# A four-layer graph network on eight cores: a later load of the head weights, one add moved from GpSimd to VectorE, and zero products on TensorE between the first steps

## The diff under test

The load of the head weights is issued after ScalarE's first activation instead of as its first instruction. For the two graphs of stream 0 VectorE adds eps, behind the variance; GpSimd only raises to the power. TensorE runs 2 zero products behind the transposes of graph 0 and 4 behind the projection of graph 1. They write a row of the score bank that nothing has filled yet; the 11 zero products of the start write there too.

```diff
     WARM_UPS = 11
+    FILLERS = (2, 4)
...
                 inv_std = rstd[s][:, g:g + 1]
-                pool.wait_ge(s_var[0], nth("variance0", q))
-                nc.gpsimd.tensor_tensor(inv_std, meanvar[s][:, g, 1:2], eps[:, 0:1], ALU.add).then_inc(s_veps[0], 1)
-                pool.wait_ge(s_veps[0], nth("scale0", q))
+                pool.wait_ge(s_veps[0], nth("variance0", q))
                 nc.gpsimd.tensor_tensor(inv_std, inv_std, minus_half[:, 0:1], ALU.pow).then_inc(s_rstd[0], 1)
...
         def _(act):
+            act.wait_ge(s_zeros, 1)
+            nc.scalar.activation(warm[:], zeros[:, 0:1], ACT.Exp).then_inc(s_warm, 1)
+
+            act.wait_ge(s_warm, 1)
             act.dma_start(Wp_sb[:], w_heads).then_inc(s_w_heads, 16)
-            act.wait_ge(s_zeros, 1)
-            nc.scalar.activation(warm[:], zeros[:, 0:1], ACT.Exp)
...
+            def variance_first(q):
+
+                s, g = divmod(q, PAIR)
+                if s == 0:
+                    row_variance(0)(q)
+                    dve.wait_ge(s_var[0], nth("variance0", q))
+                    nc.vector.tensor_scalar(rstd[s][:, g:g + 1], meanvar[s][:, g, 1:2], EPS, None,
+                                            ALU.add).then_inc(s_veps[0], 1)
+                else:
+                    row_variance(0)(q)
...
-            walk(dict(stats0=stats0, variance0=row_variance(0), normalise0=normalise0, relu0_lo=relu0_lo,
+            walk(dict(stats0=stats0, variance0=variance_first, normalise0=normalise0, relu0_lo=relu0_lo,
...
             pe.wait_ge(s_zeros, 1)
-            for _ in range(WARM_UPS):
-                mm(score_ps[:, 0, 0:P], zeros[:], zeros[:])
+            def fill(n):
+                for _ in range(n):
+                    mm(spare[LAST][:, 0:P], zeros[:], zeros[:])
+
+            fill(WARM_UPS)
             pe.wait_ge(s_ident, 1)
...
             def transpose0_first(g):
...
                 last.then_inc(s_first_ps, 1)
+                if g == 0:
+                    fill(FILLERS[0])
...
             def project_first(g):
...
                 last.then_inc(s_proj_first, 1)
+                if g == PAIR - 1:
+                    fill(FILLERS[1])
```

More of the change, by code:

```diff
@@ L248, in build @@
         s_cut_hi, s_cut_lo = (sems(n, 2) for n in ("s_cut_hi", "s_cut_lo"))
-        s_shift = sem("s_shift")
+        s_shift, s_warm = sem("s_shift"), sem("s_warm")
         s_hT_ps, s_hT_hi, s_hT_lo = (sems(n, 3) for n in ("s_hT_ps", "s_hT_hi", "s_hT_lo"))
```

## What the kernel has to compute

```python
def layernorm(x): return (x - mean(x)) / sqrt(var(x) + 1e-5)      # over the 256 features

h = relu(layernorm(x)); x = x + heads(h)       # 8 heads of 32: Xp = h @ Wp + bp; Xc = Xp @ C.T
                                               # relu(tanh(adj * (Xc @ Xp.T)) @ Xp)
h = relu(layernorm(x)); x = x + gcn(h)         # L @ (h @ W + b), L = D^-1/2 (adj + I) D^-1/2
h = relu(layernorm(x)); x = x + attention(h)   # softmax of masked leaky_relu logits, elu
h = relu(layernorm(x)); x = x + convs(h)       # three times adj @ (x @ W) + b, relu between them
```

## Where the time went without the edit

| quantity | value |
| --- | --- |
| time, median of 3 (lowest to highest) | 93.94 us (93.68 to 95.19) |
| profiled execution: its own time, span of its slowest core | 94.69 us, 92.9 us |
| spans of cores 0, 2, 3, 4, 5, 6 | 92.2, 90.4, 92.0, 92.3, 90.5, 90.2 us |
| busy share of the slowest core: PE, DVE, ACT, POOL | 94%, 74%, 70%, 55% |
| chain that ended last: PE, DVE, issue, POOL, DMA | 56%, 22%, 5%, 5%, 5% |
| heads' weights: size, issue to landing | 256 KB, 4.4 us |
| granted TensorE clock of the slowest core from 0 to 20 us | 1.00 in every microsecond |

### Profiler output for the unedited kernel

The page is one execution under the profiler, slowest core; times in us unless marked ns, Lnnn a source line. Parts: engine busy times, 40 slices in busy tenths (PEclk is TensorE's granted clock), DMA queues, the critical chain, the costliest instruction groups (busy, mean ns, idle before and its releaser), DMA issues.

```text
span 92.9 us, 2259 instructions; the slowest of 8 cores (89.9 to 92.9 us)
## 1 busy us (share of the span) xinstructions
PE 86.9 (94%) x778; PEld 77.6 (84%) x778; DVE 68.5 (74%) x208; ACT 65.2 (70%) x177; POOL 50.8 (55%) x122
## 2 busy tenths in 40 slices
PE   5968989999999999989999999998999999999970
PEld 5946979997978889658998988888999899999850
DVE  0068929994999999999997999999999650531260
ACT  5105055479999999977699999979877486845410
POOL 3043602409992189998887778986818978000000
PEclk9999999999999999999999999999999999999998
DMA  0798999910000000000000000000000030000135
GB/s 4 221 263 251 292 240 264 303 33 0 0 7 4 0 11 0 0 4 0 0 7 0 0 0 0 0 4 7 0 0 0 0 113 11 0 0 0 64 105 169
DMA packets 6155, 5.52 MB, mean 59 GB/s; under 512 B 640, under 2 KB 5376, under 8 KB 6144
## 3 DMA queue, kind: packets, MB, share of 16 engines
q1 hardware_dynamic: 6000, 5.12, 19.1%
q10 hardware_dynamic: 144, 0.26, 1.0%
HBM read 4.33 MB, written 1.05 MB: 58 GB/s over the span
## 4 chain that ended last, share of the span: by engine, by line
PE 56%; DVE 22%; issue 5%; POOL 5%; DMA 5%; ACT 4%; DVEq 0%; POOLq 0%; ACTq 0%
PE bank L755 30%; PE score_ps L755 21%; DVE scores_sb L658 5%; DMA x_in<-x 5%; DVE xn L629 3%; DVE x_res L668 2%; DVE a_products L589 2%; DVE u L678 2%; DVE x_res L684 1%; DVE hT_r_lo L643 1%; DVE x_out L737 1%; POOL rstd L365 1%; ACT wh L520 1%; PE score_ps L813 1%; PE bank L813 1%
## 5 line engine op out<-in xcount | busy, mean ns | idle before, releaser
L658 DVE TENSOR_TENSOR scores_sb<-score_ps,adjT 128x1024 f32<-128x1024 f32 x8 | 9.5, 1216 | 1.4 <-PE score_ps L755 1.4
L382 POOL TENSOR_TENSOR rstd<-rstd,minus_half 128x1 f32<-128x1 f32 x16 | 9.0, 563 | 1.3
L509 ACT ACTIVATE scores_sb<-scores_sb 128x1024 f32<-128x1024 f32 x8 | 8.5, 1075 | 0.0
L475 ACT ACTIVATE squared<-xn 128x256 f32<-128x256 f32 x16 | 6.9, 431 | 1.1 <-DVE xn L629 1.0
L629 DVE TENSOR_SCALAR xn<-x_res,sums 128x256 f32<-128x256 f32 x16 | 7.0, 446 | 0.1
L596 DVE BATCH_NORM_STATS2 stats<-x_in 128x6 f32<-128x256 f32 x8 | 3.1, 413 | 5.3 <-DMA x_in<-x 5.3
L493 ACT ACTIVATE uT<-bank,columns_sb 128x256 f32<-128x256 f32 x8 | 3.4, 474 | 5.0 <-PE bank L755 5.0
L434 POOL TENSOR_TENSOR x_res<-x_res,b_sb 128x256 f32<-128x256 f32 x8 | 5.7, 734 | 0.8 <-ACT xn L482 0.8
L482 ACT ACTIVATE xn<-x_res,shift,rstd 128x256 f32<-128x256 f32 x8 | 4.8, 603 | 1.7 <-POOL shift L396 1.7
L755 PE MATMUL score_ps<-zeros 128*128 128x128 f32 x22 | 5.1, 428 | 1.0 <-POOL zeros L341 1.0
L379 POOL TENSOR_SCALAR rstd<-squares 128x1 f32<-128x1 f32 x16 | 3.4, 212 | 4.7 <-ACT squared L475 3.4
(11 more groups left out here) (183 smaller groups left out, 340.5 us busy)
## 6 DMA issues: line engine op xcount, KB each, us to landing
out_x<-x_out SPq DMA_DIRECT2D x8, 128.0 KB, 1.7
x_in<-x SPq DMA_DIRECT2D x3, 256.0 KB, 5.4
W_sb<-w_conv SPq DMA_DIRECT2D x3, 256.0 KB, 6.6
adjT<-adj_t SPq DMA_DIRECT2D x4, 128.0 KB, 6.0
adj_in<-adj SPq DMA_DIRECT2D x4, 128.0 KB, 5.5
Wp_sb<-w_heads ACTq DMA_DIRECT2D x1, 256.0 KB, 4.4
x_in<-x SPq DMA_DIRECT2D x2, 128.0 KB, 4.5
Wg_sb<-w_gcn SPq DMA_DIRECT2D x1, 256.0 KB, 5.2
```

The costliest lines, as they stand in the source:

```text
L382: nc.gpsimd.tensor_tensor(inv_std, inv_std, minus_half[:, 0:1], ALU.pow).then_inc(s_rstd[l], 1)
L475: nc.scalar.activation(squared[s][:, g, :], xn[s][:, g, :], ACT.Square, scale=1.0 / D, accum_out=squares[s][:, g:g + 1]).then_inc(s_square ...
L509: nc.scalar.activation(t, t, ACT.Tanh).then_inc(s_tanh[i], 1)
L658: nc.vector.tensor_tensor(scores_sb[s % SCORE_BUFFERS][:, part(i, HALF), :].rearrange("p r (c n) -> p (r c) n", n=PN), score_ps[:, part(i, ...
```

## Measured

The edit cost 1.9% of the run time.

The changed kernel takes 95.63 us (median; 95.37 to 96.16) against 93.81 us of the kernel before: 1.0186 times as long, 95% interval 1.0146 to 1.0226. It is slower, by 1.9%; whether by more than 2% the interval leaves open. The ratios and their intervals compare only executions in the faster of the chip's two states, while a median is over all executions, so a ratio need not be the quotient of two medians.

What follows compares the result with a forecast made beforehand. The prediction took the first stream's chain up to uT as the bound, with the weights as new limit: uT at 9.75 + 80.7 + 0.3 = 90.7 us of span, plus 1.0 gives 91.8 us, range 90.6 to 93.3.

Steps and rivals of the forecast that it cites:

- the landing of the weights: Head weights, issued behind the activation ending at 2.64 us, take 4.4 us as before: landed at 7.1, busier cores about 7.7.
- the clock: First projection on TensorE: fillers bridge the gap, so all cores should run at the higher level, 1.96 us of projection.
- the four zero products: Fillers on TensorE behind the projection of graph 1: may hold up the next transposes by 0.3 us.
- 1.0 us between span and time: From the slowest core's span to the median time: 1.0 us added, taking 90.7 to 91.8 us.
- The first graph's x landed earlier: Start of stream 0: without the weights' 256 KB in front, x should land well ahead of 4.99 us.
- The add on VectorE: Adding eps on VectorE in stream 0's normalisation: saves perhaps 0.1 to 0.2 us more.
- strongest counter-case: Loads of x delay weights beyond 8.5 us, TensorE idles, one core projects in 3.71 us; time stays 93.5 us.
- The rule of one for one: From uT's start cores run alike, 80.6 and 80.7 us to the end: a microsecond at the start is one at the end.

## Review

### Why the prediction was wrong

**The main cause.** The forecast was 91.8 us, the measured time 95.63. The change puts the head weights' load behind ScalarE's first activation. It is issued 1.5 us later (2.25 instead of 0.72 us) and, behind the loads of x, takes 5.8 to 6.9 us to land instead of 3.3 to 5.0. So the weights land at 8.05 to 9.2 us, and TensorE, ready by about 6 to 7.5 us, idles 0.9 to 2.4 us on every core. On one or more cores of each execution compared the mean granted clock is under 0.99; in the profiled one it falls to half on core 7. With the later load alone the kernel took 95.34 us, 1.0176 times the kernel before; with all of the change but this load 93.32 us, 0.9918 times.

**The step that failed: the landing of the weights.** The prediction took the 4.4 us that the load needed when it was issued first, and added them to the new issue, for a landing at 7.1 to 7.7 us. The issue came even sooner than forecast (2.25 instead of 2.64 us); it was the 4.4 us that did not hold. The time from issue to landing changed with what was issued ahead of the load: where the same load was issued third in SyncE's line, 0.62 us sooner but ahead of the pairs of x, it landed at 5.0 to 6.5 us (that changes the queue as well as the order, and the two were not separated). From 2.25 to 9.18 us the slowest core moved 1.44 MB, of which the weights' 0.26 MB are 18%, but not evenly. The view of its DMA queues (packets, MB, share of the 16 DMA engines' time; q10 is ScalarE's queue, which holds the weights alone, q1 SyncE's), from 2.25 to 4.25, from 4.25 to 6.5 and from 6.5 to 9.18 us:

```profile
q1 hardware_dynamic: 376, 0.35, 87.4%
...
q1 hardware_dynamic: 322, 0.28, 53.6%
q10 hardware_dynamic: 117, 0.22, 45.8%
...
q1 hardware_dynamic: 829, 0.54, 74.4%
q10 hardware_dynamic: 27, 0.04, 5.9%
```

For 2.0 us no packet of the weights moved, then 117 of 144 did in 2.25 us, and the last 27 took until 9.18 us. On this core of the kernel before none moved for 1.9 us after the issue either, and then all 144 did between 2.6 and 4.8 us. So on this core the extra 2.5 us lie almost wholly in the last 27 packets. Why these came so late is open, and it differs by core: on core 0 it was the first packets that came slowly (10 of 144 from 4.0 to 5.5 us).

The Trainium skill, "DMA: Bandwidth & Descriptors", section "Queues, rings and completion order", says that each DMA engine takes turns between the queues that have work, a packet at a time. By that rule a load that has its queue to itself beside one other would get about half while both have work (an estimate from the Trainium skill's rule). The trace agrees from 4.25 to 6.5 us, with 45.8% of the DMA engines' time for the weights beside 53.6%; the rule does not give the 2.0 us ahead of the first packet or the last 27 packets.

**The step that followed from it: the clock.** The prediction had the projection run at the higher level on all cores, since x would land sooner and the added zero products would bridge the gaps. The gap that was there before, between the zero products at the start and the first transposes, did shrink (on core 7 from 1.17 to 0.53 us); a new one opened behind the transposes. Nine of 40 cores in the executions compared had a mean granted clock under 0.99, at least one in each execution, and these cores ended at 93.7 us in the median against 91.9 for the others. In the kernel before such cores were 27 of 160, in 14 of 20 executions, at 91.9 against 90.9. The slowest core of its profile, whose projection of 3.71 us the prediction put down to a gap, is not one of these: its mean was 0.996, and all 22 records of its zero products and all 16 of its projection took 421 ns or more, against 275 ns at the higher level. It had not risen yet; cores 0, 3 and 4 began their transposes at the higher level and fell to 0.50 between 7 and 12 us. So the prediction put two cases under one cause, and the count by the mean clock holds only the second. With six more zero products in the wait, and the weights late all the same (5.0 to 7.0 us after their issue), no core of 80 had a mean under 0.99, all eight cores of the profiled execution projected in 1.95 to 2.16 us, and the kernel took 94.26 us, 1.0061 times the kernel before. So of the loss of 1.86%, about 1.25 points (0.7 to 1.8, taking both intervals together) came back with the clock held up; what remains is the wait and what else the change added, not separated further.

The Trainium skill, "TensorE: Matmul & The Clock Gate", section "What's actually happening", has it that "the default state is throttled, and activity releases the throttle". The trace agrees: on core 7 of the changed kernel the records of the zero products at the start take 421 ns in the median, and the shortest, like those at 5.9 us, 275 ns.

**The term that was mis-sized: the four zero products.** The prediction gave them 0.3 us of delay. On a core at the higher level they take 1.06 us from first start to last end, and the second stream's transposes start 0.9 us after the first of them; there uT came 80.9 to 81.4 us ahead of the end, against 80.7 to 81.0 on such cores before, so the term was right. On the core at the lower level they took 1.92 us, and uT came 82.2 us ahead of the end: about 1.5 us. Without them, weights late, the kernel took 94.78 us, 1.0061 times the kernel before, so taking them out also gave back about two thirds of the loss (the two shares overlap). They cost this only behind late weights: with the weights' load put back as the first instruction the kernel took 93.32 us with them (0.9918 times the kernel before, 0.9885 to 0.9951) and 93.85 us without (0.9984, 0.9933 to 1.0035), so no cost shows there.

**The sum, term by term, on the slowest core.** (uT is the projection's result, which ScalarE writes with the bias added.) Predicted 90.7 us of span, measured 94.1. Weights 1.5 us later than the 7.7 us allowed for (9.2), projection 2.56 instead of 1.96 us (2.15 also on the cores at the higher level), time from the start of uT to the end 82.2 instead of 81.0 us: 1.5 + 0.6 + 1.2 = 3.3 of the 3.4 us.

**A slip beside it.** The prediction added 1.0 us between span and time: the median time of some executions (93.94) less the span of another one (92.9). Within one execution the difference was 1.8 us before (94.69 - 92.9) and after (95.89 - 94.1).

**What was right.** The first graph's x landed earlier: its statistics begin at 2.8 to 3.5 us instead of 3.9 to 5.6, and the transposes at 5.0 to 6.2 us instead of 6.1 to 7.8. The add on VectorE shortened the way from the variance to the power by 0.09 us (0.52 instead of 0.61 us from start to start on core 7). None of it reached the end, because the projection needs both x and the weights. The prediction had named the way it went, weights later than 8.5 us and a core at the lower level, as its strongest counter-case, but priced it at 93.5 us; it left out that the zero products would run at half speed too.

**The rule of one for one.** That a microsecond ahead of uT is one at the end held on the cores of before. It ended where uT came sooner than the rest of the work could follow: with the load put back first, and the rest of the change in place, one core began uT at 8.9 us and ended 82.3 us later, its VectorE having waited 1.2 us for the second stream's x. With the weights third in SyncE's line uT began as early as 8.4 us, yet the kernel took 93.62 us, 0.9982 times the kernel before, because the bias columns (on the slowest core) and the second stream's x then landed too late.

### What to carry to other kernels

When several loads are needed together, holding one back to speed another moves the wait; it pays only if the held one still lands ahead of its use, and its landing is estimated with what stands ahead of it in line, not from its earlier duration alone. Zero products that keep TensorE's clock up are best put where the new wait will be: behind late weights, four of them placed past the wait cost about 1.2%, and six more placed in it, with the four left where they were, gave about as much back.

### What the runs showed of the hardware

The clock of core 7 fell after the wait, not in it: TensorE idled from 6.9 to 9.2 us with 1.00 granted, worked again from 9.22 us, and the clock was 0.50 from 11 to 14 us. So a wait can be paid twice, the second time in rows that look busy. With the later load alone, on core 6, the fall came within the wait (0.67 granted from 8 to 9 us, with TensorE idle from 6.7 to 9.3), and the cost begins with the first record of the projection. The granted clock did not show the level at which a core started: on core 7 of the kernel before it read 1.00 in every microsecond up to 20 us, while every record of the zero products and of the projection took 421 ns or more instead of 275.
